# Attention logits in pairs of 64-row tiles, softmax sums by products with ones

## The edit

The logits' unit is now two heads (328 columns) on 64 of the 128 rows: unit `(half, t, g, n)` takes the rows `64 g` to `64 g + 63`, which hold four heads, so a batch has 16 units, issued in pairs with `g` 0 and 1, into three banks in turn in place of two. The masked keys are half as large. The ring of probabilities has 8 places in place of 4, and they are turned four units later in place of two. The row sums are products of a block of ones with the turned probabilities, in the same 32-column tiles as the mixing; ScalarE makes their inverse as exp(-ln(sum)). The accumulator, the reciprocal and the spreading are gone. The side work is placed behind other units, and the values of batch `b` are made in its own step. The parts of the diff that only move waits, constants or side work in ScalarE's and VectorE's steps are left out.

```diff
+GH = HH // 2
...
-        kb = [ednf[:, i * KC * HH * T:(i + 1) * KC * HH * T].rearrange("p (c h t) -> p c h t", c=KC, h=HH) for i in range(2)]
+        kb = [ednf[:, i * KC * GH * T:(i + 1) * KC * GH * T].rearrange("p (c k t) -> p c k t", c=KC, k=GH) for i in range(2)]
+        ring = [ednf[:, FFC * GN + i * 2 * T:FFC * GN + (i + 1) * 2 * T].rearrange("p (k t) -> p k t", k=2) for i in range(8)]
...
-        UNITS1 = [(half, t, n, min(3, HH - n)) for half in range(KC) for t in range(NT) for n in range(0, HH, 3)]
+        UNITS1 = [(half, t, g, n) for half in range(KC) for t in range(NT) for n in range(0, GH, 2) for g in range(2)]
         NU1 = len(UNITS1)
+        RING = 8
+        LAG = 4
+        LOGITS = [(4, 5, 2)[u % 3] for u in range(NU1 - 1)] + [5]
+        FREED = [u - max([w for w in range(u) if LOGITS[w] == LOGITS[u]] or [w - NU1 for w in range(NU1) if LOGITS[w] == LOGITS[u]]) - 1 for u in range(NU1)]
...
             def logits1(b, p, u):
-                half, t, n, w = UNITS1[u]
+
+                half, t, g, n = UNITS1[u]
+                rows = slice(64 * g, 64 * g + 64)
                 if u == 0:
                     pe.wait_ge(s_q1, 2 * b + 2)
-                if u % (NU1 // 2) == 0:
-                    pe.wait_ge(s_kb, 2 * b + half + 1)
-                since(pe, s_min, NU1 * b + u - 1)
-                mm(bank[4 + u % 2][0:TT, 0:w * T], q1[p][:, half, t * TT:(t + 1) * TT], kb[p][:, half, n:n + w, :],
-                   start=True, stop=True).then_inc(s_sps, 1)
+                    pe.wait_ge(s_kb, b + 1)
+                since(pe, s_min, NU1 * b + u - FREED[u])
+                mm(bank[LOGITS[u]][0:TT, 0:2 * T], q1[p][rows, half, t * TT:(t + 1) * TT], kb[p][rows, half, n:n + 2, :],
+                   start=True, stop=True, tile_position=(64 * g, 0)).then_inc(s_sps, 1)
 
             def turn_probs(b, u):
-                half, t, n, w = UNITS1[u]
                 pe.wait_ge(s_p, NU1 * b + u + 1)
                 since(pe, s_pt[u % 2], NU1 // 2 * b + u // 2)
                 for kt in range(NT):
-                    for i in range(w):
-                        last = nc.tensor.transpose(bank[6 + u % 2][0:TT, (kt * w + i) * TT:(kt * w + i + 1) * TT],
-                                                   ring[u % 4][0:TT, i, kt * TT:(kt + 1) * TT], ident[0:TT, 0:TT])
+                    for j in range(2):
+                        last = nc.tensor.transpose(bank[6 + u % 2][0:TT, (kt * 2 + j) * TT:(kt * 2 + j + 1) * TT],
+                                                   ring[u % RING][0:TT, j, kt * TT:(kt + 1) * TT], ident[0:TT, 0:TT])
                 last.then_inc(s_ptps, 1)
...
+            def row_sums(to, half):
+                for t in range(NT):
+                    for par in range(2):
+                        for i in range(4):
+                            last = mm(to[32 * i:32 * i + 32, :], onesz[0:TT, par, :, :], pT[half][0:TT, t, 2 * i + par, :],
+                                      start=(t == 0 and par == 0), stop=(t == 1 and par == 1),
+                                      skip_group_check=True, tile_position=(0, 32 * i))
+                return last
...
+                if half == 0:
+                    last = row_sums(bank[1][:, 2 * T:3 * T], 0)
                 last.then_inc(s_pv1, 1)
 
-            def sums1(b):
-
-                pe.wait_ge(s_rspread, b + 1)
-                for half in range(KC):
-                    for t in range(NT):
-                        last = mm(bank[2][:, half * T + t * TT:half * T + (t + 1) * TT],
-                                  rspread[0:TT, t, half * P:(half + 1) * P],
-                                  ident[0:TT, 0:TT], start=True, stop=True)
-                last.then_inc(s_rbps, 1)
+            def sums1(b, final=False):
+
+                pe.wait_ge(s_v1, b + 1 if final else b + 2)
+                row_sums(bank[3][:, 0:T], 1).then_inc(s_rbps, 1)
...
             def step1(b, p, first=False, second=False, final=False):
 
-                for u in range(NU1):
+                for u in range(0, NU1, 2):
+
                     logits1(b, p, u)
-                    if first and u == 1:
+                    logits1(b, p, u + 1)
+                    if first and u == 0:
                         shared_down(GR - 1)
                         pe.wait_ge(s_hsh, 2 * GR)
-                    if u >= 2:
-                        turn_probs(b, u - 2)
-                    elif not first:
-                        turn_probs(b - 1, NU1 - 2 + u)
-                    if not (first or second):
-                        if u == 0:
+                    for w in (u - LAG, u + 1 - LAG):
+                        if w >= 0:
+                            turn_probs(b, w)
+                        elif not first:
+                            turn_probs(b - 1, NU1 + w)
+                    if u == 2:
+                        if not (first or second):
                             turn4(b - 2)
-                        elif u == 2:
+                        values1(b, 0)
+                        values1(b, 1)
+                    elif u == 4:
+                        if not first:
+                            mix1(b - 1, 1 - p, 1)
+                        if not (first or second):
                             router(b - 2)
-                    if not first:
-                        if u == 3:
-                            mix1(b - 1, 1 - p, 1)
-                        elif u == 5:
-                            sums1(b - 1)
-                        elif u == 7:
+                    elif u == 6 and not final:
+                        turn1(b + 1)
+                    elif u == 8 and not first:
+                        sums1(b - 1)
+                    elif u == 10 and not final:
+                        keys1(b + 1)
+                    elif u == 12:
+                        if not final:
+                            queries1(b + 1)
+                        if not first:
                             project_out1(b - 1, 0)
-                        elif u == 8:
                             project_out1(b - 1, 1)
-                    if not final:
-                        if u == 4:
-                            turn1(b + 1)
-                        elif u == 6:
-                            keys1(b + 1)
-                        elif u == 9:
-                            queries1(b + 1)
-                        elif u == 11:
-                            values1(b + 1, 0)
-                            values1(b + 1, 1)
-                    if u == 10:
+                    elif u == 14:
                         if first:
-                            pe.wait_ge(s_pz, 2)
+                            pe.wait_ge(s_pz, 5)
                         mix1(b, p, 0)
...
             def probs(b, p, u):
-                half, t, n, w = UNITS1[u]
-                if u == 0:
-                    since(act, s_rinv, b - 1)
+                half, t, g, n = UNITS1[u]
                 act.wait_ge(s_min, NU1 * b + u + 1)
-                for i in range(w):
-                    col = t * HEADS + half * HH + n + i
-                    ins = acte(ring[u % 4][0:TT, i, :], ring[u % 4][0:TT, i, :], ACT.Exp, scale=-1.0,
-                               bias=mn[:, col:col + 1], accum_out=rsum[p][:, col:col + 1])
+                for j in range(2):
+                    col = t * HEADS + half * HH + GH * g + n + j
+                    ins = acte(ring[u % RING][0:TT, j, :], ring[u % RING][0:TT, j, :], ACT.Exp, scale=-1.0,
+                               bias=mn[:, col:col + 1])
                 ins.then_inc(s_p, 1)
 
             def probs_turned(b, u):
 
                 if u % 2 == 0:
                     return
-                half, t, n, w = UNITS1[u]
+                half, t, g, n = UNITS1[u]
                 act.wait_ge(s_ptps, NU1 * b + u + 1)
-                if u in (1, 7):
+                if u % (NU1 // 2) == 1:
                     since(act, s_pv1, 2 * b + half - 1)
-                nc.scalar.copy(pT[half][0:TT, :, n:n + w, t * TT:(t + 1) * TT],
-                               bank[6 + u % 2][0:TT, 0:NT * w * TT].rearrange("p (k h q) -> p k h q", k=NT, h=w)).then_inc(s_pt[1], 1)
+                    if half:
+                        since(act, s_rbps, b)
+                nc.scalar.copy(pT[half][0:TT, :, GH * g + n:GH * g + n + 2, t * TT:(t + 1) * TT],
+                               bank[6 + u % 2][0:TT, 0:NT * 2 * TT].rearrange("p (k h q) -> p k h q", k=NT, h=2)).then_inc(s_pt[1], 1)
 
             def sums1(b):
                 act.wait_ge(s_rbps, b + 1)
                 since(act, s_y1, b)
-                nc.scalar.copy(rbs[:, :, :].rearrange("p c t -> p (c t)"), bank[2][:, 0:KC * T]).then_inc(s_rbs, 1)
+                acte(rbs[:, 0, :], bank[1][:, 2 * T:3 * T], ACT.Ln).then_inc(s_lsum, 1)
+                acte(rbs[:, 1, :], bank[3][:, 0:T], ACT.Ln).then_inc(s_lsum, 1)
+                act.wait_ge(s_lsum, 2 * b + 2)
+                acte(rbs[:, :, :], rbs[:, :, :], ACT.Exp, scale=-1.0).then_inc(s_rbs, 1)
```

(125 more changed lines are left out.)

21 lines of the change are left out of this document (9 added, 12 removed).

## What the kernel has to compute

```python
logits = jnp.einsum('bhqd,bhkd->bhqk', q, k) / SCALE          # 16 heads of 16, SCALE 4
logits = logits - alpha[:, None, None] * dist[None]           # dist = |i - j|
attn = jax.nn.softmax(logits, axis=-1)
out = jnp.einsum('bhqk,bhkd->bhqd', attn, v)
out = out.transpose(0, 2, 1, 3).reshape(B, T, D)
out = out @ out_w.T + out_b
return out
```

## The kernel as it stood

| what | value |
|---|---|
| time, median of 3 runs | 652.66 us (651.71 to 653.96) |
| profiled execution | 655.19 us, span 653.4 us |
| TensorE matmuls busy | 578.5 us (89%) |
| TensorE weight loads busy | 383.5 us (59%) |
| VectorE busy | 408.1 us (62%) |
| ScalarE busy | 322.9 us (49%) |
| GpSimd busy | 292.4 us (45%) |
| chain that ended last | TensorE 60%, VectorE 18%, issue 6%, ScalarE 4% |

### Its profile

How to read it: one execution, slowest core, us unless ns; L and a number is a source line. 1 busy time by engine, 2 the same in 40 slices (tenths; PEclk the granted TensorE clock), 3 DMA queues, 4 the chain that set the end, 5 groups by cost and what they waited for, 6 DMA issues and landing times.

```text
span 653.4 us, 13696 instructions
## 1 busy us (share of the span) xinstructions
PE 578.5 (89%) x4320; PEld 383.5 (59%) x4321; DVE 408.1 (62%) x1259; ACT 322.9 (49%) x991; POOL 292.4 (45%) x249
## 2 busy tenths in 40 slices
PE   6588899899897757899999988999999999987997
PEld 4444455556545534677676665666666666665775
DVE  0356866777644884445453466777877877757853
ACT  2354255455422252233332227787787788757630
POOL 4056735655500063984250697676576634101100
PEclk9768899999997888999999979999999999999999
DMA  7550000000019113222321100010110100000002
GB/s 233 146 200 3 21 2 22 22 21 21 2 42 388 73 40 142 70 80 73 77 50 49 49 19 8 26 36 2 36 36 3 34 8 3 12 12 11 1 23 63
DMA packets 20384, 35.20 MB, mean 54 GB/s; under 512 B 4022, under 2 KB 14760, under 8 KB 19486
## 3 DMA queue, kind: packets, MB, share of 16 engines
q1 hardware_dynamic: 14764, 19.40, 9.2%
q0 software_dynamic: 2880, 6.82, 4.0%
q10 hardware_dynamic: 2692, 8.37, 3.5%
HBM read 25.41 MB, written 6.36 MB: 49 GB/s over the span
## 4 chain that ended last, share of the span: by engine, by line
PE 60%; DVE 18%; issue 6%; ACT 4%; DMA 2%; POOL 1%; DVEq 1%; ACTq 0%; SPq 0%; POOLq 0%
PE bank L758 7%; PE bank L647 7%; PE bank L482 5%; PE bank L918 4%; PE bank L664 4%; PE bank L592 3%; PE bank L885 3%; PE bank L767 3%; ACT eup L1221 2%; PE bank L506 2%; DVE eup L1678 2%; PE bank L817 2%; DVE eup L1580 2%; PE bank L796 2%; PE bank L602 2%
## 5 line engine op out<-in xcount | busy, mean ns | idle before, releaser
L1221 ACT ACTIVATE eup<-eup,mn 82x164 f32<-82x164 f32 x256 | 107.7, 423 | 45.9 <-DVE mn L1678 45.5
L1678 DVE CUSTOM_DVE_ANT_0 eup<-bank,qb 82x164 f32<-82x164 f32 x256 | 70.6, 320 | 31.2 <-PE bank L758 29.0
L758 PE MATMUL bank<-edn,eup 128*82 128x492 f32 (+1 forms) x192 | 87.4, 538 | 0.9 <-DVE h L1575 0.8
L767 PEld LDWEIGHTS bank<-ident,eup 82*82 82x82 f32 x512 | 43.7, 119 | 52.7 <-issue 35.7
L482 PE MATMUL bank<-qb,eup 128*82 128x328 f32 (+1 forms) x192 | 71.5, 480 | 1.2 <-DVE eup L1392 0.7
L647 PE MATMUL bank<-eup,tiles 128*128 x336 | 60.5, 331 | 0.6 <-issue 0.6
L767 PE MATMUL bank<-ident,eup 82*82 82x82 f32 x512 | 52.4, 235 | 4.4 <-ACT eup L1221 3.0
L2002 POOL TENSOR_TENSOR edn<-eup,hmask 128x1312 f32<-128x1312 f32 x14 | 33.0, 2377 | 47.2 <-ACT eup L1203 47.2
L1872 POOL TENSOR_TENSOR eup<-eup 128x82 f32<-128x82 f32 (+3 forms) x32 | 18.1, 595 | 74.9 <-DVE eup L1363 74.9
L1392 DVE COPY_PREDICATED eup<-cmask,bank 41x328 f32<-41x328 int32 x64 | 33.9, 541 | 23.2 <-PE bank L482 21.1
L1221 ACT ACTIVATION_READ_ACCUMULATOR eup<-eup,mn 82x1 f32 x256 | 48.2, 188 | 0.0
(11 more groups left out here) (262 smaller groups left out, 1274.1 us busy)
## 6 DMA issues: line engine op xcount, KB each, us to landing
eup<-in_eup ACTq DMA_DIRECT2D x4, 1536.0 KB, 11.6
routed_out<-tiles SPq DMA_DIRECT2D x28, 128.0 KB, 1.7
x2T<-x2Ts SPq DMA_DIRECT2D x15, 164.0 KB, 2.3
eup<-in_w SPq DMA_DIRECT2D x2, 1024.0 KB, 5.9
eup<-in_edn SPq DMA_DIRECT2D x2, 768.0 KB, 9.9
tiles<-in_edn SPq DMA_DIRECT2D x2, 768.0 KB, 13.5
rows_in<-x2s SPq DMA_DIRECT2D x8, 160.0 KB
out<-h SPq DMA_DIRECT2D x8, 160.0 KB
```

The lines of the kernel that those rows point to most:

```text
L758: mm(bank[4 + u % 2][0:TT, 0:w * T], q1[p][:, half, t * TT:(t + 1) * TT], kb[p][:, half, n:n + w, :], start=True, stop=True).then_inc(s_sp ...
L767: last = nc.tensor.transpose(bank[6 + u % 2][0:TT, (kt * w + i) * TT:(kt * w + i + 1) * TT], ring[u % 4][0:TT, i, kt * TT:(kt + 1) * TT], ...
L1221: ins = acte(ring[u % 4][0:TT, i, :], ring[u % 4][0:TT, i, :], ACT.Exp, scale=-1.0, bias=mn[:, col:col + 1], accum_out=rsum[p][:, col:col ...
L1678: ins = v.tensor_tensor_reduce(out=ring[u % 4][0:TT, i, :], in0=bank[4 + u % 2][0:TT, i * T:(i + 1) * T], in1=fade[t][:, half * HH + n + i ...
```

## A guess before measuring

TensorE was taken to bound the steady batches of the second layer's attention, busy 23.66 of 24.60 us. Eight batches at 1.8 us, plus 3, less about 1 for rearrangement, gave 16.4 us less: 636 us, between 625 and 649.

## Measured

Slower: a run takes 5.8% more time than it did.

The kernel after takes 692.38 us (median of 4 runs, 685.69 to 692.5), the kernel before 653.31 us beside it (651.71 to 654.49): ratio 1.0575, 95% interval 1.0507 to 1.0643. It is slower by 5.75% (the ratio is that of the means, 690.74 and 653.21). The profiled execution took 692.5 us, its span 690.7 us.

The account below looks back on a forecast made before the run.

Parts of the forecast that it names:

- The step that failed: Steady batches of the second layer's attention: of 2.1 us less TensorE work per batch, 1.8 us counted as time saved.
- rearrangement: Whole change: about 1 us taken off the total gain for the new order.
- TensorE's work per batch: Second layer's attention: logits 3.7 us less, old spreading 0.9 less, products with ones 2.5 more; net 2.1 us less.
- the two halves of a pair run at the same time: Logits products: a pair takes 0.65 us, so 5.2 us a batch in place of 8.9.
- The products with ones: Row sums on TensorE: two sets, each the size of one mixing, add 2.5 us per batch.
- VectorE did not become the limit: Steady batches: VectorE was to become the co-limiter near 21 us, so 1.8 us of 2.1 was counted.
- ScalarE's relief: Accumulator reads, 32 of 189 ns, go; no gain in steady batches, perhaps 3 us in all in the first batches.
- The way to the other side: Logits pairs don't overlap, sixteen products cost 9.0 us, TensorE has 1.7 us more per batch: 663 us; slower had chance 0.08.

## Afterwards

### Why the prediction was wrong

It forecast 636 us, from 652.66, and the kernel took 692.38: slower by 5.75%, where the forecast was faster.

**The main cause is a wait that the new order makes.** ScalarE copies every second unit of turned probabilities out of its bank. The order of the change puts this copy behind the exponentials of both units of the pair of logits issued one round before. TensorE can't turn the next unit before the copy, and stops for it in six of the eight rounds of a steady batch: 3.9 us of 27.27, and 22.9 us in the whole attention, where ScalarE's copies had cost it 1.4 before. With that copy alone placed one unit earlier the kernel took 671.22 us (ratio 1.0207 in place of 1.0575), the wait for it fell to 1.3 us and TensorE's clock over the attention rose from 0.88 to 0.95 of full speed. That is 3.7 of the 5.75 points.

**The step that failed** is the one that turned busy time into time: TensorE was busy for 23.66 of 24.60 us, so work taken from it was counted as time, nearly all of it ("I count 1.8 us of the 2.1"). That holds only while the order keeps TensorE fed. The change also rewrote the order, and the forecast took 1 us off for "rearrangement" without following who frees the bank of the turning products. It could have been read in the kernel, in lines that the diff as shown leaves out: ScalarE's sequence has the copy of unit u - 5 ahead of the exponentials of unit u, behind those of u - 1. The first unit of TensorE's round is u, and the unit that needs this copy is u - 3, so it waits for exponentials of a unit two later than itself. Before, the copy stood behind the exponentials of the very unit to be turned, for which TensorE has to wait anyway.

**TensorE's work per batch was mis-sized too.** The forecast had 2.1 us less. From start to start, less listed idle time, a batch has 24.62 - 0.79 = 23.8 us of TensorE before (471.72 to 496.34) and 27.27 - 3.89 = 23.4 after: 0.4 us less.
- Logits: that the two halves of a pair run at the same time was right, 0.71 to 0.76 us a pair against 1.10 to 1.17 for the same two products on all rows. The forecast had 0.65 a pair, but the old products were 9.2 us a batch and not 8.9, so 3.5 us went where 3.7 were counted. The Trainium skill, TensorEngine Tiling (Array Packing), Overview, has up to twice the speed for 64 rows; the trace gives 1.11 / 0.71, about 1.6 times.
- The products with ones took 1.23 to 1.26 us a half from start to start, 2.5 a batch, as forecast. Put into the kernel before by themselves, in place of the accumulator and the spreading, they made it 15.6 us slower (669.2 against 653.65, ratio 1.0218), 11.8 of it in the attention by the profiled execution. That is a cost the forecast did see, and it set it against a saving that did not come.
- The missing term is in the products around them. The 64 turning products of a batch went from 5.2 us to 6.3. They take 5.7 with the copy early and 5.4 with the copy early and logits on all rows, so some 0.3 us comes with the half rows and 0.6 with the stops. The value, key, router and output products took 0.4 us more between them, the mixing 0.1 less. The Trainium skill, TensorEngine Tiling (Array Packing), Tiling Modes, says that changing the tiling mode drains the engine; the trace is in line with that: eight turning products take 0.61 to 0.70 us behind a half-row pair and 0.57 to 0.66 behind products on all rows, some 0.04 us each time.
- Half-row pairs bring nothing that can be measured in time: with the copy placed early the kernel stands at 1.0207 with them and at 1.0214 with all rows. With half rows TensorE waits more for VectorE's copies (9.6 us in place of 3.2) and has a lower clock (0.95 in place of 0.99).

**The clock was not in the forecast.** It was 1.00 all through the attention before. After, it fell to the 1.2 GHz level in a stretch of most batches, behind rounds with idle gaps of 0.4 to 1.2 us, and a steady batch with such a stretch took 29.1 to 30.6 us in place of 27.2. At full clock a batch costs 2.67 us more than before, 21 us for eight; the attention grew by 39.5, of which 2.4 are value products that the change moved into it, so by difference the clock has about 16, an estimate. With the gaps filled by products that nobody reads, some 25 us of them, the clock was 0.97 and the attention 4 us shorter, though a batch at full clock was 1.0 us longer. Filling the gaps or shortening them (the copy placed early) both bring the clock back, so the fall comes from idle time, and the wait is paid twice. The Trainium skill, TensorE: Matmul & The Clock Gate, Part 1, also has the clock follow how busy the engine was of late; the trace agrees: 0.88 with the gaps and 0.97 with them filled.

**VectorE did not become the limit.** The forecast had it near 21 us a batch and cut the gain for it; it was busy for 17.70 us of 27.27, and most of its idle time before the logits' minimum, 6.5 us of 6.7, was waiting for TensorE.

**ScalarE's relief was over-read.** The accumulator's reads show as 6.1 us a batch, but they overlap the exponentials: in ScalarE's timeline before, these started 0.42 us apart (387.88, 388.30, 388.71, 389.13, 389.55); without the accumulator four of 0.42 us each take 1.40 us, so they start (1.40 - 0.42) / 3 = 0.33 apart. 32 x 0.09 = 2.9 us. The forecast had 3 us in all from the first batches; with only the row sums changed in the kernel before, the time from the first logits product to the first mixing went from 23.2 us to 22.5. With the accumulator and the spreading put back in the new order the kernel took 709.49 us (ratio 1.0775): the wait for the copy stayed at 22.0 us and the clock fell to 0.79. How much of that is ScalarE's is not shown.

**The way to the other side was not the one that came.** It had the halves of a pair not overlapping, 663 us; they overlap, and the kernel is slower by another 29 us.

What stays open: with the copy early, 2.07% are left, which is the size of the row sums alone (2.18%). That the one is the other was not tried; in that kernel TensorE still waits 9.6 us for VectorE's copies.

### What to carry to other kernels

When a change rewrites the order as well as the work, follow each buffer that the bounding engine reuses: who frees it, and what stands ahead of that in the freeing engine's sequence. A copy that frees a bank goes ahead of work that waits for the bounding engine's newest output. And price idle gaps on TensorE twice, for the wait and for the clock: here the kernel with less work on TensorE and the same wait (the accumulator in place of the products with ones) had a lower clock, 0.79 against 0.88, and took 709.49 us against 692.38.

### What was not expected of the hardware

- In the steady batches no idle gap of TensorE was over 1.2 us, and it still went to its lower clock in the rounds that followed (at 515 us, 3.9 us of gaps in the batch before). With filler products in the gaps the clock stayed at 1.00 from 410 us on.
- Some 25 us of additional TensorE work, placed in waits, made the kernel no slower (1.0474 in place of 1.0575, with intervals that overlap).
- Exponentials of 82x164 start 0.42 us apart with the accumulator and 0.33 without, though the record of the accumulator's read alone shows 0.19 us.
